# A fused Mamba-2, memory-attention and MLP layer on one core: the exponential of dt ahead of y's copies, the attention's transposes inside the recurrence

### What is the reference?

```python
xn = layernorm(x)
# s: a Mamba-2 block, then an attention over a pool of at most 50 chosen tokens
zxbcdt = rmsnorm(xn) @ in_w.T              # z 256, xBC 512, dt 4 (one for each head)
xBC = silu(conv(xBC) + conv_b)             # 4 taps along time
dt  = softplus(dt + dt_bias)
h_t = h_{t-1} * exp(dt_t * A) + (dt_t * x_t) B_t ;  y_t = h_t C_t      # 4 heads of 64
y   = rmsnorm((y + D * x) * silu(z)) @ out_w.T
scores = sigmoid(relu(y @ w1.T) @ w2.T)    # the best 50 tokens over 0.5 make the pool
attn   = softmax(mask(q(y) @ k(pool).T / 4)) ;  retrieved = attn @ v(pool)
s = xn + y + sigmoid([y, retrieved] @ gate_w.T) * retrieved * mask
g = silu(mlp(xn))                          # three layers, 256 to 512 to 512 to 128, weights of +1 and -1
out = x + s * g
```

### What was edited?

ScalarE's exponential of `dt` for the next sequence is issued ahead of the two copies of `y`, instead of behind them. On TensorE the recurrence is issued in two pieces: the first block of tokens for all heads and the second block for heads 0 and 1; then the attention's transposes of sequence `b - 3`; then the second block for heads 2 and 3, which ends with `y_done`. The last step is as before.

```diff
--- before.py
+++ after.py
@@ -455,18 +455,22 @@
                     last = mm(o, ident_bf[:, :], mask[:, :, :], start=False, stop=True)
                 last.then_inc(S["seg_done"], 1)
 
-            def recur(b):
-                pe.wait_ge(S["mix_ready"], 3 * b + 3)
-                pe.wait_ge(S["x_scaled"], 2 * b + 1)
+            def recur(b, parts=(0, 1, 2)):
+
+                if 0 in parts:
+                    pe.wait_ge(S["mix_ready"], 3 * b + 3)
+                    pe.wait_ge(S["x_scaled"], 2 * b + 1)
+                    for h in range(HEADS):
+                        c = slice(h * HD, (h + 1) * HD)
+                        mm(pY[:, c], mix[:, 0, h, :], dtx[:, 0, c], start=True, stop=True)
                 for h in range(HEADS):
-                    c = slice(h * HD, (h + 1) * HD)
-                    mm(pY[:, c], mix[:, 0, h, :], dtx[:, 0, c], start=True, stop=True)
-                for h in range(HEADS):
-                    c = slice(h * HD, (h + 1) * HD)
-                    o = pY[:, DI + h * HD:DI + (h + 1) * HD]
-                    mm(o, mix[:, 1, h, :], dtx[:, 0, c], start=True, stop=False)
-                    last = mm(o, mix[:, 2, h, :], dtx[:, 1, c], start=False, stop=True)
-                last.then_inc(S["y_done"], 1)
+                    if 1 + h // 2 in parts:
+                        c = slice(h * HD, (h + 1) * HD)
+                        o = pY[:, DI + h * HD:DI + (h + 1) * HD]
+                        mm(o, mix[:, 1, h, :], dtx[:, 0, c], start=True, stop=False)
+                        last = mm(o, mix[:, 2, h, :], dtx[:, 1, c], start=False, stop=True)
+                if 2 in parts:
+                    last.then_inc(S["y_done"], 1)
 
             def gated_T(b):
                 pe.wait_ge(S["yg_ready"], b + 1)
@@ -668,9 +672,10 @@
                 if has(b, -PICK):
                     pool_vectors(b - PICK)
                 layer3(b)
-                recur(b)
+                recur(b, (0, 1))
                 if has(b, -ATTEND):
                     attention_T(b - ATTEND)
+                recur(b, (2,))
                 if has(b, -1):
                     scorer_row(b - 1)
 
@@ -895,9 +900,9 @@
                     mean_score(b - PICK)
                 if has(b, -BLEND):
                     gate_tanh(b - BLEND)
+                exp_dt(b + 1)
                 if has(b, -1):
                     y_out(b - 1)
-                exp_dt(b + 1)
                 decay_exp(b, 0)
                 if has(b, -1):
                     y_T_out(b - 1)
```

### What did one profiled run look like?

One profiled execution on the slowest core, in us unless ns is written; L12 is line 12 of the kernel. 1 busy time (PEld: TensorE's weight loads), 2 busy tenths in 40 slices (PEclk: granted clock), 3 DMA queues, 4 the chain that ended last, 5 costly groups with the idle time before them and its releaser, 6 DMA issues.

```text
span 437.3 us, 9088 instructions
## 1 busy us (share of the span) xinstructions
PE 384.8 (88%) x2744; PEld 283.4 (65%) x2744; DVE 332.9 (76%) x871; ACT 233.6 (53%) x659; POOL 308.5 (71%) x820
## 2 busy tenths in 40 slices
PE   2278979797999899998989898999999899999895
PEld 1145757575676677686766666776768677667673
DVE  3874848595988979696979889797979697965531
ACT  2224545564656565546657565656564575654431
POOL 5876666584867969686878879696978687654351
PEclk9999969898999999898999999999999899999955
DMA  5100000000000000000000000000000000000000
GB/s 127 38 1 13 3 14 1 15 1 13 2 14 2 25 1 16 14 1 26 3 25 2 25 2 27 1 16 13 1 14 2 14 1 14 2 15 12 2 25 24
DMA packets 14616, 6.24 MB, mean 14 GB/s; under 512 B 4036, under 2 KB 14568, under 8 KB 14568
## 3 DMA queue, kind: packets, MB, share of 16 engines
q1 hardware_dynamic: 12648, 5.64, 4.7%
q10 hardware_dynamic: 1920, 0.02, 0.2%
HBM read 3.36 MB, written 2.10 MB: 12 GB/s over the span
## 4 chain that ended last, share of the span: by engine, by line
PE 46%; DVE 37%; issue 9%; ACT 4%; POOL 2%; DMA 1%; DVEq 0%; POOLq 0%; ACTq 0%
DVE acc L1084 9%; DVE h_lo L1105 6%; DVE xn L1053 3%; PE bank L534 3%; PE bank L535 3%; DVE xbc L1092 3%; PE bank L488 3%; PE bank L612 3%; ACT h_hi L792 2%; DVE yg L1124 2%; PE bank L436 2%; DVE ysum L1119 2%; DVE mix L1113 2%; PE bank L489 2%; PE bank L453 2%
## 5 line engine op out<-in xcount | busy, mean ns | idle before, releaser
L1084 DVE SCALAR_TENSOR_TENSOR acc<-bank,cw,acc 128x253 f32<-128x253 f32 (+2 forms) x192 | 78.4, 472 | 0.4 <-ACT acc L763 0.4
L1105 DVE SCALAR_TENSOR_TENSOR h_lo<-bank,h_hi 128x512 f16<-128x512 f32 x64 | 43.9, 686 | 23.0 <-ACT h_hi L792 22.7
L534 PE MATMUL bank<-h_hi,k 128*128 128x256 f16 x256 | 58.5, 273 | 3.3 <-DVE h_lo L1105 3.3
L535 PE MATMUL bank<-h_lo,k 128*128 128x256 f16 x256 | 58.4, 272 | 0.0
L792 ACT ACTIVATE h_hi<-bank 128x512 f16<-128x512 f32 x64 | 38.0, 594 | 34.9 <-PE bank L535 25.2
L1113 DVE TENSOR_TENSOR mix<-decay,bank 128x512 f32<-128x512 f32 x48 | 31.4, 681 | 13.3 <-ACT decay L798 13.3
L798 ACT ACTIVATE decay<-bank 128x512 f32<-128x512 f32 x48 | 29.0, 604 | 19.3 <-PE bank L455 19.3
L1092 DVE SCALAR_TENSOR_TENSOR xbc<-cth,acc 128x512 f32<-128x512 f32 x32 | 34.5, 1077 | 0.0
L534 PEld LDWEIGHTS bank<-h_hi,k 128*128 128x128 f16 x256 | 25.9, 101 | 10.1 <-issue 6.9
L1398 POOL TENSOR_TENSOR sp<-sp 128x8 f32<-128x8 f32 x112 | 25.3, 226 | 8.8
L763 ACT ACTIVATE acc<-bank,cb_sb,cw 128x256 f32<-128x256 f32 x64 | 31.0, 569 | 0.5 <-PE bank L403 0.5
(11 more groups left out here) (234 smaller groups left out, 1234.4 us busy)
## 6 DMA issues: line engine op xcount, KB each, us to landing
xall<-in_L_attn_x SPq DMA_DIRECT2D x16, 128.0 KB, 2.3
out<-obuf SPq DMA_DIRECT2D x16, 128.0 KB, 1.9
seg_r<-parts SPq DMA_DIRECT2D x48, 2.0 KB
inw_ld<-in_L_attn_in_w SPq DMA_DIRECT2D x1, 384.0 KB
k_ld<-in_L_ffn_k SPq DMA_DIRECT2D x1, 256.0 KB, 3.0
seg_l<-parts SPq DMA_DIRECT2D x16, 6.0 KB
outw_ld<-in_L_attn_out_w SPq DMA_DIRECT2D x1, 128.0 KB, 4.3
gatew_ld<-in_L_attn_gate_w SPq DMA_DIRECT2D x1, 128.0 KB, 3.6
```

The costliest lines, as they stand in the source:

```text
L534: mm(o, k1_16[:, k, m * P:(m + 1) * P], h1_hi[:, k, :], start=k == 0, stop=False)
L535: last = mm(o, k1_16[:, k, m * P:(m + 1) * P], h1_lo[:, k, :], start=False, stop=k == FB - 1)
L1084: v.scalar_tensor_tensor(acc[:, c, late:], src[:, i * T:(i + 1) * T - late], cw[:, c, k:k + 1], acc[:, c, late:], ALU.mult, ALU.add).then_ ...
L1105: v.scalar_tensor_tensor(lo[:, c, :], F[half][:, :].rearrange("p (c t) -> p c t", c=2), 0.0, hi[:, c, :], ALU.max, ALU.subtract).then_inc( ...
```

### How long did it take before?

| what | before |
|---|---|
| time, median of 3 runs (lowest, highest) | 437.0 us (434.49, 438.11) |
| the profiled execution's own time | 439.38 us |
| its span | 437.3 us |
| busy: PE, DVE, ACT, POOL | 88%, 76%, 53%, 71% |
| chain that ended last: PE, DVE, issue, ACT | 46%, 37%, 9%, 4% |
| VectorE's operand of the exponential, in the step at 226 us | begins 226.18, takes 0.16 |
| y's two copies on ScalarE (L827), same step | begin 226.89, take 0.63 |
| the exponential of dt (L754), same step | begins 227.41, takes 0.21 |
| attention weights (L1175), step at 217 us | begin 217.63, take 0.60 |
| y's last output projection matmuls (L489), step at 226 us | begin 226.47, take 0.39 |
| x by token (xtok, L803), step at 244 us | begins 244.66, takes 0.60 |

### Did it help?

Run time went up by 0.66%.

| what | before | after |
|---|---|---|
| time, median of 14 runs each (lowest, highest) | 436.89 us (434.49, 438.11) | 438.62 us (437.13, 442.06) |
| ratio to before, 95% interval | | 1.0066 (1.0039 to 1.0093) |
| the profiled execution's own time | 439.38 us | 438.57 us |
| its mean granted clock of TensorE | 0.947 | 0.953 |

The change made the kernel 0.66% slower, by the ratio. The profiled execution of before was slower than every timed one of before, so the two spans (437.3 and 436.5 us) are no measure of the change. What a step does at a given clock can be compared all the same. Ratios here are taken over undisturbed executions alone; the medians beside them are of all.

What follows compares the result with a forecast made beforehand. VectorE was taken to set most of a step, with TensorE joining between dt's projection and layer 1. From 437.0 us, about 4.5 (net 4 to 6 over some 12 steps, y's delay held included) came off: 432.5 us, range 427 to 440.

Steps and rivals of the forecast that it cites:

- an earlier exponential starts GpSimd's softplus about 1 us sooner: On ScalarE, the exponential's operand is complete at 226.34 but it starts at 227.41; ahead of y's copies, softplus starts about 1.0 us earlier.
- this is no gain by itself: On VectorE, the earlier softplus alone was to save nothing, since VectorE would only wait for decay instead.
- this pays by moving GpSimd's base and dtx away from VectorE's xbc: With dtx 0.85 us earlier, xbc runs free and ends 0.6 us sooner; net 0.3 to 0.6 us a step.
- y's delay was already counted in the saving: Transposes ahead of heads 2 and 3 cost 0.2 to 0.4 us a step, 3 to 4 in all, held already counted.
- The rival named beside the forecast: Slowing of xn and xbc moves to other VectorE instructions, only y's delay stays: 437 plus 3.5, 440.5 us; no own chance given.

### Why was the prediction wrong?

The forecast was 432.5 us, 1% faster, and the kernel became 0.66% slower: 438.62 us. The main cause is the place of the attention's transposes. Issued ahead of the last part of the recurrence, they delay y, and once the exponential is early that delay lies wholly on the loop that sets the step; in that order more steps were also lengthened by falls of TensorE's clock. With the exponential moved alone the kernel took 429.18 us (428.2 to 431.05); with the transposes moved as well, 438.62 (437.13 to 442.06). They take back 9.4 us where the exponential brings 7.8 (436.97 to 429.18). Measured side by side on one chip, the order with the transposes behind y took 427.59 us, though it issued them twice, and the kernel after 439.2.

- **That an earlier exponential starts GpSimd's softplus about 1 us sooner: right.** Its first GpSimd instruction waited 0.44 us for the exponential, where it had waited 1.48. That this is no gain by itself was right too: VectorE's wait for GpSimd's softplus fell from 20.8 to 4.8 us, and its wait for the decay rose from 9.9 to 26.5.
- **That this pays by moving GpSimd's base and dtx away from VectorE's xbc: right, in kind and in size.** xbc's mean fell from 1077 to 775 ns and VectorE's busy time from 332.9 to 318.5 us. With the exponential alone a step at the full clock (TensorE's clock granted in full) fell from 23.57 to 22.98 us: 0.59, where the forecast had xbc end 0.6 us sooner. The rows show an instruction of VectorE that ends just after one of GpSimd: in the exponential-alone kernel xn took 1.41 us and ended at 285.13, 0.09 after dtx; where dtx started behind it, xn took 0.75 us. The Trainium skill, "SBUF — State Buffer", section "SBUF: two separate sides", says that VectorE and GpSimd share one pair of ports, which one of them locks for a whole instruction when VectorE's is of certain kinds. The trace agrees, with the 0.09 us between the two ends.
- **That y's delay was already counted in the saving: this step failed.** The forecast put the delay at about 0.43 us and the cost at 0.2 to 0.4 us a step, and then left it out of the sum. It let xn end with dtx, whatever y did, and took the gain from xbc behind it, with VectorE as the engine that sets the step. But with xbc freed VectorE is ahead, and TensorE sets the step: the chain that ended last went from 46% TensorE and 37% VectorE to 71% and 16%. The transposes put 0.66 us between two pairs of the recurrence's matmuls (0.88 us from start to start for 0.22), ysum waited for y in 13 steps, 1.22 us each at the full clock, and TensorE waited 0.80 us for xn. From xn's transposes on TensorE to the next ysum the kernel after takes 20.00 us, and 19.29 with the transposes behind y. From ysum to xn's transposes it takes 3.37 for 3.69, since a later xn collides less with dtx. The net is 0.39 us a step, on top of the 0.59 saved, and not in it. 12 steps of 0.39 are 4.7 us.
- **TensorE's clock was not in the sum: this was the larger omission.** In the profiled execution of the kernel after, 5 of 12 steps take 24.9 us, 1.56 more than 23.37, since the granted clock is 0.50 for 3.4 us a little behind the wait for xn (1.4 us behind it in the step at 193 us). With the exponential alone only the first of the 12 steps is over 24 us. From the ysum at 96.5 us, 12 steps took 288.26 us in the kernel after (to 384.76) and 277.01 with the exponential alone (96.45 to 373.46). The 11.25 us between them are 4.7 of y's delay and 7.8 of lengthened steps (5 x 1.56), less 1.25 by which the other's 12 steps exceed 12 x 22.98.
- **The net against before.** At the full clock a step is 0.20 us shorter than before (23.37 for 23.57), 2.4 us in 12, where the forecast had 4.5. Of the 6.1 us by which the forecast missed, this is about 2; the other 4 are, by estimate, lengthened steps. What turns 2.4 us less into 1.7 us more is that the kernel after has more of them than the kernel before, and that each costs it more. An execution of before with no fall of the clock past 121 us, up to its last steps, took 433.33 us, 3.6 under its median of 436.89, so it has typically two or three at about 1.4 us (24.96 for 23.55 in one of them). The kernel after has five in its profiled execution, whose 438.57 us is close to its median. Those counts for the timed executions are inferred from their times and mean clocks, since few of each kernel were traced: two of before and two of after, and the second of after had three, past 120 us, in 435.7 us.
- **The rival named beside the forecast** (VectorE's slowing only moves elsewhere, 440.5 us) had a near time, by luck. Half its reason was right, that y's delay stays; the other half was wrong, since VectorE did lose its slow instructions and the falls of the clock filled the gap.

That it is the place and not the work of the transposes was tested directly. A second pass of them inside the recurrence made the full-clock step 0.44 us longer (23.81). The same pass behind y left three steps at 68.95 us for 68.94. The two kernels took 441.49 and 427.59 us in all.

What stays open is why the clock falls in just these steps, and so how the place of the transposes brings about the larger part of the loss. It falls shortly after TensorE was partly idle, at x's transposes and the wait for xn, busy for 0.86 of 2.00 us. But another step of the same execution had the same stretch and kept its clock. The kernel with two passes inside waits the same 0.80 us for xn and has no lengthened step from 97 us on in its profiled execution, which was its fastest. The one with the transposes moved alone has two in three. No run changed that wait without changing the step's length.

### What carries over to other kernels?

When one part of a change takes time off the engine that sets a step, ask which engine sets it next, and price the other parts on that engine's loop: a delay that had 0.2 us of slack before may have none afterwards. Short work that nobody is waiting for belongs behind the instruction that closes the loop, where it fills a wait, and not ahead of it. When steps come in a pattern, compare the sum of a whole pattern and not its most frequent step. Price two parts of a change apart, and in experiments run them apart.

### What did the runs show of the hardware that was not expected?

- More work on TensorE made the kernel no slower: with a second pass of transposes behind y three full-clock steps took 68.95 us, for 68.94 with one. Two of the three were shorter (about 22.77 us for 22.98), since the later dtx on GpSimd no longer held up xn on VectorE (0.75 us for 1.41), and the third was longer (23.42).
- VectorE and GpSimd lengthened each other both ways. Beside a dtx that started 0.04 us earlier, xbc took 1.54 us for 0.68; where xbc started 0.09 us ahead (213.71 and 213.80), it kept its 0.68 and dtx took 1.49 for 1.04.
- TensorE's clock dropped to 1.2 GHz in a kernel with an 88% busy TensorE, 1.4 us behind a stretch of 2 us in which it had waited for 0.34 and for 0.80 us; the same stretch in another step was followed by no drop. A drop cost about 1.56 us in a step that TensorE set, and 1.0 to 1.4 us in the kernel before, where VectorE set most of it. The Trainium skill, "TensorE: Matmul & The Clock Gate", section "Part 1: The HAM clock gate (the "warmup" mystery)", names the two levels of 1.2 and 2.4 GHz. The trace agrees: each of its stretches is at 0.50 or 1.00, and the 0.99 of a window is a mean over a change.
- The drops came in every third step of 23.37 us (in two profiled executions), in two steps of three with the transposes moved alone, and past 121 us not at all with steps of 22.98 or 23.81 (in one each). Executions of one and the same kernel differ by them: the kernel after took 438.57 us with five lengthened steps and 435.7 with three.
